# Tree outputs of a language-model tower: node banks copied under the token's path, levels weighed once per tile

## The chip, the cores and the metric

The program runs on one core of one Trainium2 chip. The metric is the device time of one execution in microseconds: the median of 3 runs is 4446.63 us (4446.29 to 4447.47). The five engines of a core run side by side and wait for each other through semaphores: TensorE (PE; PEld is its weight load), VectorE (DVE), ScalarE (ACT), GpSimd (POOL) and the sync engine (SP). TensorE writes into PSUM, eight banks of 512 f32 a partition; DVE and ACT read PSUM, GpSimd doesn't.

## The reference

A tower of four layers over 2 x 1024 tokens of width 64: an embedding, then attention and feed-forward parts that are each added to h. The change is in the feed-forward part of the first layer, a binary tree of 255 nodes (depth 7, eight levels). A token walks from the root to a leaf; each node has its own 64 x 64 matrix.

```
current = 0                                   # for each token
for _ in range(DEPTH + 1):
    score = x . w1s[current] + b1s[current]
    current = current * 2 + (score > 0) + 1   # left or right child
path_weights = gelu(abs(scores))              # one weight a level
out = sum over the 8 levels: path_weights[l] * (x @ w2s[node_l] + b2s[node_l])
```

So a token uses one node of each level. The kernel multiplies every token by all node matrices and keeps the eight products on its path.

## The kernel before

Tokens stand as 16 tiles of 128, a token a partition. Stages follow each other with a barrier between; no engine starts the next stage before all have ended this one.

`tree_gates` computes the scores of all nodes for all tokens (`logits`), turns them into 0/1 (`right`, L1001), and builds `mask` level by level: 1 for a node on the token's path, else 0 (L1005 to L1010). ACT takes Abs and Gelu of the scores meanwhile (L973, L975), and DVE multiplies them in (L1012): `gates[token, node]` is the path weight on the path and 0 elsewhere. The bias part is added to h there. The node matrices are split into three bf16 parts beside this.

`tree_outputs` is the stage of the change. For each tile TensorE makes 32 banks; a bank holds 8 nodes of 64 columns, as three bf16 matmuls of 128 x 512 (L1083 to L1086). Before it writes a bank again it waits until the one that stood there eight banks earlier has been used. Each bank is weighed by the gates and added up:

- ACT weighs 10 banks a tile into a ring of 5 buffers (`by_act`), as 8 activations of 64 columns, with the gate as scale (L1104).
- DVE weighs 22 (L1147), a product of the PSUM bank with the gates, each spread over 64 columns: 8 into a ring of 4 buffers for GpSimd (`handed`), 14 for itself; it adds its own up in `acc_v` (L1132, 13 adds).
- GpSimd adds the 10 of ACT and the 8 of DVE into `acc` (L1172, L1176: 17 adds of 128 x 512), each after the one before.
- At a tile's end DVE waits for GpSimd's last add, adds `acc` to `acc_v` (L1155), sums the 8 nodes' columns (L1157) and adds that to h (L1161). Then it begins the next tile.

Nothing plans the order: each engine goes through its own instructions in the order of the text, in a loop over pairs of tiles. No DMA runs in this stage.

Of the kernel before, what the change touches and what calls it, by code (L numbers as in the profile page):

```python
# [16 lines left out]
U32 = mybir.dt.uint32  # L17
ALU = mybir.AluOpType
# [3 lines left out]
P = 128  # L22
# [831 lines left out]
def tree_ffn(nc, m, d):  # L854

    with Stage(nc, "tree") as s:
        own = {"gates": s.sb("gates", [P, NT, NODES]), "x": s.sb("x", [P, 2, T], BF16),
               "w": s.sb("w", [P, 3, NODES * D], BF16)}
        tree_gates(nc, m, own, d)
        tree_outputs(nc, m, own)


def tree_gates(nc, m, own, d):

    h, ident, xT, mask, x_parts, w_parts = (  # L870
        m["h"], m["ident"], m["xT"], own["gates"], own["x"], own["w"])
    with Stage(nc, "gate") as s:
        w1 = s.sb("w1", [D + 1, NODES])
        logits = s.sb("logits", [P, NT, NODES])
        right = s.sb("right", [P, NT, NODES], BF16)
# [106 lines left out]
        def _(v):  # L982
# [19 lines left out]
            step(v.memset(mask[:, :, NODES - 1:NODES], 0.0))  # L1002
            v.memset(mask[:, :, 0:1], 1.0).then_inc(gates_ready, 1)
            v.wait_ge(gates_ready, 1)
            for level in range(TREE_DEPTH):  # L1005
                n = 2 ** level
                here = slice(n - 1, 2 * n - 1)
                kids = mask[:, :, 2 * n - 1:4 * n - 1].rearrange("p t (k c) -> p t k c", c=2)
                step(v.tensor_tensor(kids[:, :, :, 1], mask[:, :, here], right[:, :, here], ALU.mult))
                step(v.tensor_tensor(kids[:, :, :, 0], mask[:, :, here], kids[:, :, :, 1], ALU.subtract))  # L1010
            v.wait_ge(gelu_kept, 1)
# [11 lines left out]
def tree_outputs(nc, m, own):  # L1023

    h, gates, x_parts, w_parts = m["h"], own["gates"], own["x"], own["w"]
    WIDE = NODES_PER_BANK * D
    PER = NODE_CHUNKS
    BY_ACT = [c for c in range(PER) if c % 3 == 1 and c < PER - 3]  # L1030
    BY_VECTOR = [c for c in range(PER) if c not in BY_ACT]
    VECTOR = [c for c in BY_VECTOR if c % 3 == 2 or c >= PER - 8]
    POOL = [c for c in range(PER) if c not in VECTOR]
    HANDED = [c for c in POOL if c in BY_VECTOR]
    OWN = len(VECTOR) - 1
    HANDED_RING, ACT_RING = 4, 5
    assert len(HANDED) % HANDED_RING == 0 and len(BY_ACT) % ACT_RING == 0

    def used(t, order, chunks, c, ring):


        n = chunks.index(c) - ring
        return (t if n < 0 else t + 1) * len(order) + (order.index(chunks[n]) + 1)

    with Stage(nc, "treeo") as s:
        x_now = s.sb("x_now", [P, 2, 2, P], BF16)
        handed = s.sb("handed", [P, HANDED_RING, WIDE])
        by_act = s.sb("by_act", [P, ACT_RING, WIDE])
        mine = s.sb("mine", [P, 2, WIDE])
        acc = s.sb("acc", [P, WIDE])  # L1050
        acc_v = s.sb("acc_v", [P, WIDE])
        out = s.sb("out", [P, D])
        act_spare = s.sb("act_spare", [P, 2])
        ps = [s.ps(f"ps{k}", [P, 512]) for k in range(BANKS)]
        names = ["x_kept", "bank_made", "weighed", "act_weighed", "added", "mine_added", "fold_step", "act_step"]
        x_kept, bank_made, weighed, act_weighed, added, mine_added, fold_step, act_step = [s.sem(n) for n in names]


        block = s.block()
        ALL = list(range(PER))  # L1060

        def is_weighed(engine, t, c):

            order, sem = (BY_ACT, act_weighed) if c in BY_ACT else (BY_VECTOR, weighed)
            engine.wait_ge(sem, (t + 1) * len(order) + (order.index(c) + 1))

        def product(c):

            if c in BY_ACT:
                return by_act[:, BY_ACT.index(c) % ACT_RING, :]  # L1070
            return handed[:, HANDED.index(c) % HANDED_RING, :]

        @block.tensor
        def _(pe):
            with pe.Fori(0, NT // 2) as i:
                for par in range(2):
                    t = i * 2 + par
                    pe.wait_ge(x_kept, t + 1)
                    for c in range(PER):
                        before = ALL[c - BANKS]  # L1080
                        order, sem = (BY_ACT, act_weighed) if before in BY_ACT else (BY_VECTOR, weighed)
                        pe.wait_ge(sem, used(t, order, ALL, c, BANKS))
                        for k in range(3):  # L1083
                            mm = pe.matmul(ps[c % BANKS][:, :], x_now[:, par, k // 2, :],  # L1084
                                           w_parts[:, k, c * WIDE:(c + 1) * WIDE], start=(k == 0), stop=(k == 2))
                        mm.then_inc(bank_made, 1)  # L1086

        @block.scalar
        def _(a):
# [6 lines left out]
            def weigh(t):  # L1096
                for c in BY_ACT:
                    n = BY_ACT.index(c)
                    a.wait_ge(bank_made, t * PER + (c + 1))
                    a.wait_ge(added, used(t, POOL, BY_ACT, c, ACT_RING))  # L1100
# [13 lines left out]
            weigh(NT - 2)  # L1114
            weigh(NT - 1)

        @block.vector
        def _(v):
            def nodes(ap):
                return ap.rearrange("p (n o) -> p n o", o=D)  # L1120

            v.engine_nop().then_inc(weighed, len(BY_VECTOR))
            with v.Fori(0, NT // 2) as i:
                for par in range(2):
                    t = i * 2 + par

                    def add_own(n):

                        is_weighed(v, t, VECTOR[n])
                        if n > 1:  # L1130
                            v.wait_ge(mine_added, i * (2 * OWN) + (par * OWN + n - 1))
                        v.tensor_tensor(acc_v[:, :], acc_v[:, :], mine[:, n % 2, :], ALU.add).then_inc(mine_added, 1)  # L1132

                    pending = []
                    for c in BY_VECTOR:
                        gate = gates[:, bass.ds(t, 1), c * NODES_PER_BANK:(c + 1) * NODES_PER_BANK]
                        gate = gate.rearrange("p t n -> p (t n)").unsqueeze(2).broadcast_to([P, NODES_PER_BANK, D])
                        v.wait_ge(bank_made, t * PER + (c + 1))
                        if c in VECTOR:
                            n = VECTOR.index(c)  # L1140
                            if n > 2:
                                v.wait_ge(mine_added, i * (2 * OWN) + (par * OWN + n - 2))
                            dst = acc_v[:, :] if n == 0 else mine[:, n % 2, :]
                        else:
                            v.wait_ge(added, used(t, POOL, HANDED, c, HANDED_RING))
                            dst = product(c)
                        v.tensor_tensor(nodes(dst), nodes(ps[c % BANKS][:, :]), gate, ALU.mult).then_inc(weighed, 1)  # L1147
                        while pending:
                            add_own(pending.pop())
                        if c in VECTOR and n > 0:  # L1150
                            pending.append(n)
                    add_own(pending.pop())
                    v.wait_ge(added, (t + 2) * len(POOL))
                    v.wait_ge(mine_added, (i * 2 + (par + 1)) * OWN)
                    v.tensor_tensor(acc_v[:, :], acc_v[:, :], acc[:, :], ALU.add).then_inc(fold_step, 1)  # L1155
                    v.wait_ge(fold_step, i * 6 + (par * 3 + 1))
                    v.tensor_reduce(out[:, :], acc_v[:, :].rearrange("p (n o) -> p o n", o=D), AX.X,  # L1157
                                    ALU.add).then_inc(fold_step, 1)
                    v.wait_ge(fold_step, i * 6 + (par * 3 + 2))
                    now = h[:, bass.ds(t, 1), :].rearrange("p t c -> p (t c)")  # L1160
                    v.tensor_tensor(now, now, out[:, :], ALU.add).then_inc(fold_step, 1)  # L1161
                    v.wait_ge(fold_step, i * 6 + (par * 3 + 3))

        @block.gpsimd
        def _(g):
            g.engine_nop().then_inc(added, len(POOL))
            with g.Fori(0, NT // 2) as i:
                for par in range(2):
                    t = i * 2 + par
                    is_weighed(g, t, POOL[0])  # L1170
                    is_weighed(g, t, POOL[1])
                    g.tensor_tensor(acc[:, :], product(POOL[0]), product(POOL[1]), ALU.add).then_inc(added, 2)  # L1172
                    for n in range(2, len(POOL)):
                        is_weighed(g, t, POOL[n])
                        g.wait_ge(added, (t + 1) * len(POOL) + n)
                        g.tensor_tensor(acc[:, :], acc[:, :], product(POOL[n]), ALU.add).then_inc(added, 1)  # L1176
# [2090 lines left out]
def layouts(i):  # L3267
# [11 lines left out]
    a["tree_w1"] = cat([w1s, np.zeros((D + 1, 1), np.float32)], 1)  # L3279
# [65 lines left out]
```

## Time and profile before

| | us |
|---|---|
| median of 3 runs | 4446.63 |
| the profiled execution, whole time | 4447.79 |
| its span, first to last instruction | 4446.0 |
| tree outputs, first matmul to the next stage's first operation | 473.64 to 980.86 |

Shares of the span: PE 79%, DVE 73%, ACT 42%, POOL 42%. The mean granted clock of TensorE is 0.788 of 2.4 GHz. These are means over nine stages with different limits; a change in one is read from that stage's window. A group of instructions has a line, engine, operation, tile out<-in with its shape, its count, its busy time and the mean of one, then the idle time of the engine ahead of it and what ended it. An add of GpSimd or DVE can be longer than its work, since the record counts time in which it is held up at SBUF.

### The profile page before, as it was taken

To read this page: it belongs to the slowest core of one execution; us is meant where nothing else is said; L and a number is where in the kernel's file an instruction comes from. 1 tells how busy PE (TensorE), PEld (TensorE's weight loads), DVE (VectorE), ACT (ScalarE), POOL (GpSimd) and SP (SyncE) were. 2 spreads that over 40 slices of the span, in tenths; PEclk is the share of its full clock that TensorE was granted. 3 is DMA by queue.
4 is the path that set the end of the run, shared out by engine and by line. 5 is a ranking of instruction groups with operands and counts; after the bars stand their busy time and mean duration, and the time that the engine had idled before them with its cause. 6 is when DMAs were issued, how large, how long until landed. Compare 5 with 4: busy or idle time off the path is not lost. (4 is left out here: it accounts for less than half of the span.)

```text
span 4446.0 us, 49693 instructions
## 1 busy us (share of the span) xinstructions
PE 3514.1 (79%) x13870; PEld 2082.9 (47%) x13871; DVE 3251.3 (73%) x7629; ACT 1872.7 (42%) x4058; POOL 1879.7 (42%) x1391
## 2 busy tenths in 40 slices
PE   4554777665889999899999998977358888888676
PEld 2223323233444444455444444545347766677564
DVE  5985888875999999334999942248888888888255
ACT  3864655541245454343555553321024434444311
POOL 0000588861277777461777775000023333333200
PEclk7785788875999999899999998986665555555555
DMA  0002000001122232110222231000000000000000
GB/s 24 0 0 66 13 1 1 1 6 46 38 66 69 67 81 71 37 46 19 74 75 76 73 80 36 1 6 20 13 2 0 0 0 0 0 0 0 4 7 10
DMA packets 68808, 125.68 MB, mean 28 GB/s; under 512 B 31156, under 2 KB 32886, under 8 KB 66936
## 3 DMA queue, kind: packets, MB, share of 16 engines
q0 software_dynamic: 32768, 67.17, 6.0%
q1 hardware_dynamic: 35832, 56.18, 4.5%
q8 instruction: 76, 1.25, 0.1%
q14 instruction: 132, 1.08, 0.1%
HBM read 122.75 MB, written 0.52 MB: 28 GB/s over the span
## 5 line engine op out<-in xcount | busy, mean ns | idle before, releaser
L2511 POOL DMA_INDIRECT pkm_got<-in_pk_rows,pkm_rows x1024 | 1084.4, 1059 | 614.4 <-issue 312.1
L2039 POOL TENSOR_TENSOR gat_e<-gat_e,gat_cnt 128x2048 f32<-128x2048 f32 x64 | 351.5, 5493 | 1046.0 <-DVE gat_e L2063 1046.0
L2805 ACT ACTIVATE pkm_e_now<-pkm_ps_l 128x512 f32<-128x512 f32 x512 | 305.6, 597 | 608.0 <-PE pkm_ps_l L2596 549.5
L2596 PE MATMUL pkm_ps_l<-pkm_simT,pkm_pick 128*128 128x512 f32 x1024 | 543.4, 613 | 1.3 <-DVE pkm_y_now L3157 0.7
L1986 PE MATMUL gat_ps_a<-graph_feat,gat_turned 128*128 128x5 f32 x2048 | 431.0, 339 | 133.1 <-ACT gat_turned L2023 133.1
L2572 PE MATMUL pkm_ps_kv<-pkm_w_now,pkm_table 128*128 128x512 f32 x1024 | 527.7, 597 | 2.1 <-DVE pkm_w_now L3135 2.1
L1986 PEld LDWEIGHTS gat_ps_a<-graph_feat,gat_turned 128*128 128x128 f32 x2048 | 431.5, 315 | 161.0 <-ACT gat_turned L2023 160.2
L1084 PE MATMUL treeo_ps<-tree_w,treeo_x_now 128*128 128x512 bf16 x1536 | 370.1, 405 | 127.5 <-DVE treeo_handed L1147 115.3
L3135 DVE SCALAR_TENSOR_TENSOR pkm_w_now<-pkm_ps_m,pkm_e_now 128x512 f32<-128x512 f32 x512 | 348.7, 681 | 113.0 <-PE pkm_ps_kv L2572 99.9
L1104 ACT ACTIVATE treeo_by_act<-treeo_ps,tree_gates 128x64 f32<-128x64 f32 x1280 | 279.5, 332 | 206.4 <-PE treeo_ps L1084 175.5
L3148 DVE TENSOR_REDUCE pkm_mx<-pkm_ps_m 128x1 f32<-128x128 f32 (+7 forms) x128 | 97.0, 758 | 350.9 <-PE pkm_ps_m L2638 350.9
L2023 ACT COPY gat_turned<-gat_ps_t 128x512 f32<-128x512 f32 x256 | 147.5, 583 | 435.2 <-PE gat_ps_t L1972 435.2
L2786 ACT ACTIVATE pkm_got<-pkm_got,pkm_weight 128x128 f32<-128x128 f32 x1024 | 325.1, 393 | 1.8 <-DMA pkm_got<-in_pk_rows,pkm_rows 1.5
L1084 PEld LDWEIGHTS treeo_ps<-tree_w,treeo_x_now 128*128 128x128 bf16 x1536 | 155.5, 103 | 341.8 <-DVE treeo_handed L1147 122.7
L2572 PEld LDWEIGHTS pkm_ps_kv<-pkm_w_now,pkm_table 128*128 128x128 f32 x1024 | 196.2, 192 | 171.2 <-issue 136.7
L2596 PEld LDWEIGHTS pkm_ps_l<-pkm_simT,pkm_pick 128*128 128x128 f32 x1024 | 181.1, 193 | 169.3 <-issue 144.5
L1972 PE MATMUL gat_ps_t<-ident,gat_e 128*128 128x128 f32 x1024 | 238.9, 394 | 9.0 <-POOL gat_e L2039 9.0
L1172 POOL TENSOR_TENSOR treeo_acc<-treeo_handed,treeo_by_act 128x512 f32<-128x512 f32 x16 | 20.3, 1266 | 530.0 <-DVE treeo_acc_v L1147 474.4
L824 PE MATMUL field_ps<-field_bell,field_amp 128*128 128x512 f32 x256 | 125.4, 653 | 140.8 <-DVE field_amp L772 140.8
L1176 POOL TENSOR_TENSOR treeo_acc<-treeo_acc,treeo_by_act 128x512 f32<-128x512 f32 x144 | 224.9, 1562 | 11.4 <-ACT treeo_by_act L1104 0.2
L2600 PE MATMUL pkm_ps_m<-pkm_rankT,pkm_pick_sign 128*128 128x512 bf16 x512 | 196.3, 383 | 19.0 <-DVE pkm_w_now L3135 18.4
L2132 DVE CUSTOM_DVE_ANT_0 gat_seen<-graph_a_src,gat_work 128x2048 f32<-128x2048 f32 x64 | 209.4, 3272 | 1.5
(658 smaller groups left out, 6731.0 us busy)
## 6 DMA issues: line engine op xcount, KB each, us to landing
pkm_table<-in_pk_table SPq DMA_DIRECT2D x128, 256.0 KB, 2.7
pkm_got<-in_pk_rows,pkm_rows POOLq DMA_INDIRECT x1024
gate_raw<-in_tree_w SPq DMA_DIRECT2D x16, 512.0 KB, 8.4
pkm_pick<-in_pk_pick SPq DMA_DIRECT2D x1, 2048.0 KB
conv_ids<-in_ids SPq DMA_DIRECT2D x2, 512.0 KB, 6.0
emb_pos<-in_positions SPq DMA_DIRECT2D x1, 1024.0 KB
keys_src<-in_edges SPq DMA_DIRECT2D x1, 1024.0 KB
keys_dst<-in_edges SPq DMA_DIRECT2D x1, 1024.0 KB
```

Source lines behind the costliest of these rows:

```text
L1084: mm = pe.matmul(ps[c % BANKS][:, :], x_now[:, par, k // 2, :], w_parts[:, k, c * WIDE:(c + 1) * WIDE], start=(k == 0), stop=(k == 2))
L1104: last = a.activation(by_act[:, n % ACT_RING, k * D:k * D + D], ps[c % BANKS][:, k * D:k * D + D], ACT.Copy, scale=gate)
L1176: g.tensor_tensor(acc[:, :], acc[:, :], product(POOL[n]), ALU.add).then_inc(added, 1)
L1972: mm = pe.transpose(ps_t[q % 2][:, j, :], e1[:, hd, c:c + P], ident[:, :])
L1986: mm = pe.matmul(ps_as[r][:, hd * 8:hd * 8 + GE + 1], turned[:, q % 2, j, :], feat[:, u, hd, :], start=(u == 0), stop=(u == NT - 1))
L2039: g.tensor_tensor(e1[:, hd, :], e2[:, hd % 2, :], cnt[:, r, :], ALU.mult).then_inc(weighted, 1)
L2511: g.indirect_dma_start(got[:, q % GOT_RING, k, :], None, d["pk_rows"], bass.IndirectOffsetOnAxis(ap=rows[:, r, i, k:k + 1].bitcast(U32), a ...
L2572: pe.matmul(ps_kv[:, seg % 2, :], table[:, n // PIECE % RING, n % PIECE, :], w_now[:, n % 2, :], start=(c == 0), stop=(c == CHUNKS - 1)).t ...
L2596: pe.matmul(ps_l[:, n % 2, :], pick[:, c, :], simT[:, u % 2, hh, :], start=True, stop=True).then_inc(l_made, 1)
L2786: op = a.activation(got[:, slot, k, :], got[:, slot, k, :], ACT.Copy, scale=weight[:, g % 2, 2 * t + hh, k:k + 1])
L2805: a.activation(e_now[:, n % 2, :], ps_l[:, n % 2, :], ACT.Exp).then_inc(exp_done, 1)
L3135: v.scalar_tensor_tensor(w_now[:, n % 2, :], ps_m[:, n % 2, :], RANK_BASE, e_now[:, n % 2, :], ALU.is_gt, ALU.mult).then_inc(w_done, 1)
```

## The change

The nodes move by one: node 0 becomes an empty column (zero weights and bias, mask 0) and the root is node 1, so a level begins at a power of two, and from level 4 on each level fills whole banks: banks 2 and 3, 4 to 7, 8 to 15, 16 to 31. Banks 0 and 1 hold the levels 0 to 3.

- In `tree_gates`, `right` uses the memory of a new tile `path` (U16), and the finished 0/1 mask is copied into `path` ahead of the product with the Gelu: `v.tensor_copy(path, mask)`.
- In `tree_outputs`, for levels 4 to 7 DVE doesn't weigh: it copies a bank under the path as predicate onto its level's buffer `chosen` (8 x 64 columns; a column is written where the predicate isn't zero). As a token has one node a level, each buffer holds in the end one nonzero row of 64, unweighed.
- Banks 0 and 1 are weighed by DVE as before, into `short`. Four banks a tile (2, 22, 9 and 29) are weighed by ACT as before.
- GpSimd does nothing until a tile's 28 DVE banks are done; then it folds and weighs, adds to h, and clears `chosen` for the tile after next. `chosen`, `short` and `by_act` exist twice, for even and odd tiles.
- DVE sums the gates of each of the four levels once, ahead of the first tile (`level_gate`).
- TensorE's banks come in the order 16, 0, 17, 1, 18, 2, ...: the deepest level alternates with the others. The loops of DVE and GpSimd are written out for all 16 tiles; TensorE's and ACT's stay loops.

The core of the diff (`tree_outputs`, new lines; removed ones are those quoted by the program above):

```diff
+    ORDER = [c for pair in zip(range(PER // 2, PER), range(PER // 2)) for c in pair]
+    BY_ACT = [ORDER[n] for n in (5, 12, 19, 26)]
+    BY_VECTOR = [c for c in ORDER if c not in BY_ACT]
+    SELECT = 4
+            for k in range(SELECT):          # DVE, ahead of the first tile
+                n = 16 << k
+                last = v.tensor_reduce(level_gate[:, :, k], gates[:, :, n:2 * n], AX.X, ALU.add)
+            for t in range(NT):
+                par = t % 2
+                v.wait_ge(cleared, t + 1)
+                for c in BY_VECTOR:
...
+                    v.wait_ge(bank_made, t * PER + (at + 1))
+                    same = [n for n, b in enumerate(BY_VECTOR[:BY_VECTOR.index(c)]) if b > 1 and level(b) == level(c)]
+                    if c > 1 and same:
+                        v.wait_ge(weighed, (t + 1) * len(BY_VECTOR) + (same[-1] + 1))
+                    if c < 2:
+                        out = short[:, par, c, :].rearrange("p (n o) -> p n o", o=D)
+                        v.tensor_tensor(out, bank, spread(gates), ALU.mult).then_inc(weighed, 1)
+                    else:
+                        v.copy_predicated(chosen[:, par, level(c), :, :], spread(path), bank).then_inc(weighed, 1)
+                # GpSimd, per tile; step() waits for the instruction before
+                g.wait_ge(weighed, (t + 2) * len(BY_VECTOR))
+                wide = chosen[:, par, :, :, :]
+                step(g.tensor_tensor(part[:, :], short[:, par, 0, :], short[:, par, 1, :], ALU.add))
+                step(g.tensor_tensor(half[:, :, :, :], wide[:, :, 0:4, :], wide[:, :, 4:8, :], ALU.add))
+                g.wait_ge(act_weighed, (t + 2) * len(BY_ACT))
+                for n in range(len(BY_ACT)):
+                    step(g.tensor_tensor(part[:, :], part[:, :], by_act[:, par, n, :], ALU.add))
+                g.memset(wide, 0.0).then_inc(cleared, 1)
+                step(g.tensor_tensor(half[:, :, 0:2, :], half[:, :, 0:2, :], half[:, :, 2:4, :], ALU.add))
+                step(g.tensor_tensor(half[:, :, 0, :], half[:, :, 0, :], half[:, :, 1, :], ALU.add))
+                gate = level_gate[:, t, :]
+                step(g.tensor_tensor(half[:, :, 0, :], half[:, :, 0, :],
+                                     gate.unsqueeze(2).broadcast_to([P, SELECT, D]), ALU.mult))
+                step(g.tensor_tensor(part[:, 0:256], part[:, 0:256], part[:, 256:512], ALU.add))
+                four = part[:, 0:256].rearrange("p (k o) -> p k o", o=D)
+                step(g.tensor_tensor(four, four, half[:, :, 0, :], ALU.add))
+                step(g.tensor_tensor(part[:, 0:128], part[:, 0:128], part[:, 128:256], ALU.add))
+                step(g.tensor_tensor(part[:, 0:64], part[:, 0:64], part[:, 64:128], ALU.add))
+                step(g.tensor_tensor(h[:, t, :], h[:, t, :], part[:, 0:64], ALU.add))
```

## Rows read from the trace of the kernel before

**Rows 1.** Grouped lines of 473 to 985: busy us, mean ns, then idle before.

```profile
L1084 PE MATMUL treeo_ps<-tree_w,treeo_x_now 128*128 128x512 bf16 x1536 | 370.1, 405 | 127.5 <-DVE treeo_handed L1147 115.3 <-DVE treeo_mine L1147 7.3 <-ACT treeo_x_now L1093 4.5
...
L1176 POOL TENSOR_TENSOR treeo_acc<-treeo_acc,treeo_by_act 128x512 f32<-128x512 f32 x144 | 224.9, 1562 | 11.4 <-ACT treeo_by_act L1104 0.2
L1132 DVE TENSOR_TENSOR treeo_acc_v<-treeo_acc_v,treeo_mine 128x512 f32<-128x512 f32 x208 | 194.0, 933 | 0.6
...
L1147 DVE TENSOR_TENSOR treeo_mine<-treeo_ps,tree_gates 128x512 f32<-128x512 f32 x208 | 141.2, 683 | 14.4 <-DVE treeo_acc_v L1132 2.3 <-PE treeo_ps L1084 1.6
```

**Rows 2.** Line 1157, the fold: ns min/median/max, first and last start.

```profile
L1157 DVE TENSOR_REDUCE treeo_out<-treeo_acc_v x16: 1010/1011/1012, 507.4 to 978.5; 128x64 f32<-128x512 f32 x16
```

**Rows 3.** Waits of 473 to 985: who for whom, us, times, longest.

```profile
PE treeo_ps L1084 <- DVE treeo_handed L1147: 115.3, 15, 9.1
...
DVE treeo_acc_v L1155 <- POOL treeo_acc L1176: 44.1, 16, 3.9
```

**Rows 4.** Windows: length, busy (count) of five engines, granted clock, DMA share, GB/s.

```profile
640.00:656.00 16.00, 16.00 (x76) 7.28 (x75) 15.43 (x24) 12.25 (x56) 15.29 (x10) 1.00 0.01 2
...
667.00:671.00 4.00, 3.82 (x10) 1.35 (x11) 4.00 (x7) 0.00 (x0) 3.44 (x3) 0.50 0.00 0
...
1300.00:1600.00 300.00, 284.32 (x1013) 134.38 (x1011) 281.91 (x1241) 149.13 (x367) 219.70 (x199) 0.99 0.26 70
```

**Rows 5.** Timeline inside one tile: start us, length us, engine, line [idle before].

```profile
641.16 1.75 ACT L1104 ACTIVATE treeo_by_act<-treeo_ps,tree_gates 128x64 f32<-128x64 f32 x8 [0.19 <-PE treeo_ps L1084]
...
646.99 0.31 ACT L1104 ACTIVATE treeo_by_act<-treeo_ps,tree_gates 128x64 f32<-128x64 f32 x1 [0.19 <-PE treeo_ps L1084]
...
640.45 0.68 DVE L1147 TENSOR_TENSOR treeo_mine<-treeo_ps,tree_gates 128x512 f32<-128x512 f32 x1
641.05 0.67 DVE L1147 TENSOR_TENSOR treeo_handed<-treeo_ps,tree_gates 128x512 f32<-128x512 f32 x1
```

**Rows 6.** Timeline of GpSimd and DVE, end and start of a tile.

```profile
653.71 0.93 DVE L1132 TENSOR_TENSOR treeo_acc_v<-treeo_acc_v,treeo_mine 128x512 f32<-128x512 f32 x1
654.78 0.69 DVE L1147 TENSOR_TENSOR treeo_mine<-treeo_ps,tree_gates 128x512 f32<-128x512 f32 x1
...
663.59 0.69 DVE L1155 TENSOR_TENSOR treeo_acc_v<-treeo_acc_v,treeo_acc 128x512 f32<-128x512 f32 x1 [3.93 <-POOL treeo_acc L1176]
664.32 1.01 DVE L1157 TENSOR_REDUCE treeo_out<-treeo_acc_v 128x64 f32<-128x512 f32 x1
...
667.40 1.26 POOL L1172 TENSOR_TENSOR treeo_acc<-treeo_handed,treeo_by_act 128x512 f32<-128x512 f32 x1 [3.94 <-DVE treeo_handed L1147]
...
667.63 0.68 DVE L1147 TENSOR_TENSOR treeo_handed<-treeo_ps,tree_gates 128x512 f32<-128x512 f32 x1
...
668.74 1.26 POOL L1176 TENSOR_TENSOR treeo_acc<-treeo_acc,treeo_handed 128x512 f32<-128x512 f32 x1
...
669.43 1.13 DVE L1132 TENSOR_TENSOR treeo_acc_v<-treeo_acc_v,treeo_mine 128x512 f32<-128x512 f32 x1
```

**Rows 7.** GpSimd's other sizes: ns min/median/max, first and last start.

```profile
L2039 POOL TENSOR_TENSOR gat_e<-gat_e,gat_cnt x64: 4513/4552/6539, 3265.3 to 4165.9; 128x2048 f32<-128x2048 f32 x64
...
L2494 POOL MEMSET pkm_kT<- x1: 6919/6919/6919, 1054.2 to 1054.2; 64x8192 f32 x1
```

**Rows 8.** Grouped lines of the gate stage on DVE, 405 to 424.

```profile
L1012 DVE TENSOR_TENSOR tree_gates<-tree_gates,gate_logits 128x4096 f32<-128x4096 f32 x1 | 4.4, 4425 | 2.7 <-ACT gate_logits L975 2.7
L1001 DVE TENSOR_SCALAR gate_right<-gate_logits 128x4096 bf16<-128x4096 f32 x1 | 2.3, 2294 | 5.8 <-ACT gate_logits L967 5.8
```

**Rows 9.** TensorE's first matmuls of the stage; a reduce of 2048 elsewhere.

```profile
473.64 11.61 PE L1084 MATMUL treeo_ps<-tree_w,treeo_x_now 128*128 128x512 bf16 x43 [4.48 <-ACT treeo_x_now L1093]
...
L1540 DVE TENSOR_REDUCE wav_norm<-wav_square x1: 2285/2285/2285, 4295.8 to 4295.8; 128x32 f32<-128x2048 f32 x1
```

**Rows 10.** Timeline at the stage's end: last write of h, next stage.

```profile
979.70 0.22 DVE L1161 TENSOR_TENSOR h<-h,treeo_out 128x64 f32 x1
...
980.86 1.22 DVE L108 TENSOR_REDUCE lnret_mean<-h 128x16 f32<-128x1024 f32 x1 [0.94 <-PEq L47]
```

More of the change, by code:

```diff
@@ L17 @@
 U32 = mybir.dt.uint32
+U16 = mybir.dt.uint16
 ALU = mybir.AluOpType
@@ L862, in tree_ffn @@
         own = {"gates": s.sb("gates", [P, NT, NODES]), "x": s.sb("x", [P, 2, T], BF16),
-               "w": s.sb("w", [P, 3, NODES * D], BF16)}
+               "w": s.sb("w", [P, 3, NODES * D], BF16),
+               "path": s.sb("path", [P, NT, NODES], U16)}
         tree_gates(nc, m, own, d)
@@ L868, in tree_gates @@
 def tree_gates(nc, m, own, d):
-    h, ident, xT, mask, x_parts, w_parts = (
-        m["h"], m["ident"], m["xT"], own["gates"], own["x"], own["w"])
+    h, ident, xT, mask, path, x_parts, w_parts = (
+        m["h"], m["ident"], m["xT"], own["gates"], own["path"], own["x"], own["w"])
     with Stage(nc, "gate") as s:
@@ L874, in tree_gates @@
         logits = s.sb("logits", [P, NT, NODES])
-        right = s.sb("right", [P, NT, NODES], BF16)
+        right = path[:, :, :].bitcast(BF16)
         rest = s.sb("rest", [D, T])
@@ L1001, in _ @@
             step(v.tensor_scalar(right[:, :, :], logits[:, :, :], 0.0, None, ALU.is_gt))
-            step(v.memset(mask[:, :, NODES - 1:NODES], 0.0))
-            v.memset(mask[:, :, 0:1], 1.0).then_inc(gates_ready, 1)
+            step(v.memset(mask[:, :, 0:1], 0.0))
+            v.memset(mask[:, :, 1:2], 1.0).then_inc(gates_ready, 1)
             v.wait_ge(gates_ready, 1)
@@ L1006, in _ @@
                 n = 2 ** level
-                here = slice(n - 1, 2 * n - 1)
-                kids = mask[:, :, 2 * n - 1:4 * n - 1].rearrange("p t (k c) -> p t k c", c=2)
+                here = slice(n, 2 * n)
+                kids = mask[:, :, 2 * n:4 * n].rearrange("p t (k c) -> p t k c", c=2)
                 step(v.tensor_tensor(kids[:, :, :, 1], mask[:, :, here], right[:, :, here], ALU.mult))
                 step(v.tensor_tensor(kids[:, :, :, 0], mask[:, :, here], kids[:, :, :, 1], ALU.subtract))
+            v.tensor_copy(path[:, :, :], mask[:, :, :])
             v.wait_ge(gelu_kept, 1)
@@ L1023, in tree_outputs @@
 def tree_outputs(nc, m, own):
-    h, gates, x_parts, w_parts = m["h"], own["gates"], own["x"], own["w"]
+    h, gates, path, x_parts, w_parts = m["h"], own["gates"], own["path"], own["x"], own["w"]
     WIDE = NODES_PER_BANK * D
     PER = NODE_CHUNKS
[L1030 to L1043, printed above, removed]
+    ORDER = [c for pair in zip(range(PER // 2, PER), range(PER // 2)) for c in pair]
+    BY_ACT = [ORDER[n] for n in (5, 12, 19, 26)]
+    BY_VECTOR = [c for c in ORDER if c not in BY_ACT]
@@ L1045, in tree_outputs, with level, used @@
+    SELECT = 4
+    STEPS = 10 + len(BY_ACT)
+    def level(c):
+        return next(k for k in range(SELECT) if c < 4 << k)
+    def used(t, order, n):
+        return (t if n < BANKS else t + 1) * len(order) + (order.index(ORDER[n - BANKS]) + 1)
     with Stage(nc, "treeo") as s:
         x_now = s.sb("x_now", [P, 2, 2, P], BF16)
[L1047 to L1050, printed above, removed]
@@ L1051, in tree_outputs @@
-        acc_v = s.sb("acc_v", [P, WIDE])
-        out = s.sb("out", [P, D])
+        chosen = s.sb("chosen", [P, 2, SELECT, NODES_PER_BANK, D])
+        short = s.sb("short", [P, 2, 2, WIDE])
+        by_act = s.sb("by_act", [P, 2, len(BY_ACT), WIDE])
+        level_gate = s.sb("level_gate", [P, NT, SELECT])
+        half = s.sb("half", [P, SELECT, 4, D])
+        part = s.sb("part", [P, WIDE])
         act_spare = s.sb("act_spare", [P, 2])
         ps = [s.ps(f"ps{k}", [P, 512]) for k in range(BANKS)]
-        names = ["x_kept", "bank_made", "weighed", "act_weighed", "added", "mine_added", "fold_step", "act_step"]
@@ L1056, in tree_outputs @@
-        x_kept, bank_made, weighed, act_weighed, added, mine_added, fold_step, act_step = [s.sem(n) for n in names]
+        names = ["x_kept", "bank_made", "weighed", "act_weighed", "cleared", "gates_summed", "pool_step", "act_step"]
+        x_kept, bank_made, weighed, act_weighed, cleared, gates_summed, pool_step, act_step = [s.sem(n) for n in names]
         block = s.block()
[L1060 to L1071, printed above, removed]
         @block.tensor
@@ L1078, in _ @@
                     pe.wait_ge(x_kept, t + 1)
-                    for c in range(PER):
-                        before = ALL[c - BANKS]
+                    for n, c in enumerate(ORDER):
+                        before = ORDER[n - BANKS]
                         order, sem = (BY_ACT, act_weighed) if before in BY_ACT else (BY_VECTOR, weighed)
-                        pe.wait_ge(sem, used(t, order, ALL, c, BANKS))
+                        pe.wait_ge(sem, used(t, order, n))
                         for k in range(3):
-                            mm = pe.matmul(ps[c % BANKS][:, :], x_now[:, par, k // 2, :],
+                            mm = pe.matmul(ps[n % BANKS][:, :], x_now[:, par, k // 2, :],
                                            w_parts[:, k, c * WIDE:(c + 1) * WIDE], start=(k == 0), stop=(k == 2))
@@ L1094, in _, with weigh @@
             a.copy(x_now[:, 1, :, :], x_parts[:, :, P:2 * P]).then_inc(x_kept, 1)
[L1096 to L1100, printed above, removed]
+            def weigh(t, par):
+                a.wait_ge(cleared, t + 1)
+                for n, c in enumerate(BY_ACT):
+                    at = ORDER.index(c)
+                    a.wait_ge(bank_made, t * PER + (at + 1))
                     for k in range(NODES_PER_BANK):
@@ L1103, in weigh @@
                         gate = gates[:, bass.ds(t, 1), node:node + 1].rearrange("p t n -> p (t n)")
-                        last = a.activation(by_act[:, n % ACT_RING, k * D:k * D + D],
-                                            ps[c % BANKS][:, k * D:k * D + D], ACT.Copy, scale=gate)
+                        last = a.activation(by_act[:, par, n, k * D:k * D + D],
+                                            ps[at % BANKS][:, k * D:k * D + D], ACT.Copy, scale=gate)
                     last.then_inc(act_weighed, 1)
@@ L1109, in _ @@
                 for par in range(2):
-                    weigh(i * 2 + par)
+                    weigh(i * 2 + par, par)
                     a.wait_ge(bank_made, (i * 2 + (par + 1)) * PER)
@@ L1113, in _ @@
                            ).then_inc(x_kept, 1)
-            weigh(NT - 2)
-            weigh(NT - 1)
+            weigh(NT - 2, 0)
+            weigh(NT - 1, 1)
         @block.vector
         def _(v):
-            def nodes(ap):
-                return ap.rearrange("p (n o) -> p n o", o=D)
             v.engine_nop().then_inc(weighed, len(BY_VECTOR))
[L1123 to L1162, printed above, removed]
@@ new lines, in _, with spread @@
+            for k in range(SELECT):
+                n = 16 << k
+                last = v.tensor_reduce(level_gate[:, :, k], gates[:, :, n:2 * n], AX.X, ALU.add)
+            last.then_inc(gates_summed, 1)
+            for t in range(NT):
+                par = t % 2
+                v.wait_ge(cleared, t + 1)
+                for c in BY_VECTOR:
+                    cols = slice(c * NODES_PER_BANK, (c + 1) * NODES_PER_BANK)
+                    at = ORDER.index(c)
+                    bank = ps[at % BANKS][:, :].rearrange("p (n o) -> p n o", o=D)
+                    def spread(ap):
+                        return ap[:, t, cols].unsqueeze(2).broadcast_to([P, NODES_PER_BANK, D])
+                    v.wait_ge(bank_made, t * PER + (at + 1))
[7 more added lines that the diff above has]
+                        v.copy_predicated(chosen[:, par, level(c), :, :], spread(path), bank).then_inc(weighed, 1)
@@ L1164, in _ @@
         @block.gpsimd
         def _(g):
[L1166 to L1176, printed above, removed]
+            g.memset(chosen[:, 0, :, :, :], 0.0).then_inc(cleared, 1)
@@ new lines, in _, with step @@
+            g.memset(chosen[:, 1, :, :, :], 0.0).then_inc(cleared, 1)
+            g.wait_ge(gates_summed, 1)
+            for t in range(NT):
+                par = t % 2
+                steps = 0
+                def step(ins):
+                    nonlocal steps
+                    steps += 1
+                    ins.then_inc(pool_step, 1)
+                    g.wait_ge(pool_step, t * STEPS + steps)
+                g.wait_ge(weighed, (t + 2) * len(BY_VECTOR))
[17 more added lines that the diff above has]
+                step(g.tensor_tensor(h[:, t, :], h[:, t, :], part[:, 0:64], ALU.add))
+                assert steps == STEPS
```

6 lines of the change are left out of this document (3 added, 3 removed).

## The prediction

> **What bounds the kernel now.** The change touches one stage, tree outputs, with a last edit in the stage ahead of it. I read the grouped lines of that stage first [rows 1]: TensorE 370 us busy, GpSimd's adds 1562 ns each, DVE's adds (L1132) 933 ns against 683 ns for its products (L1147). The once-per-tile fold then gives the period: 16 of them from 507.4 to 978.5, so 471.1 / 15 = 31.4 us a tile [rows 2]. The waits say what ends last there [rows 3]: at each tile's end TensorE stands 115.3 us in all (15 times, 7.7 us each) behind DVE's first product of the next tile, because DVE itself stood 44.1 us (16 times, 2.8 us each) for GpSimd's running sum before it could fold. So a tile is: TensorE fills, the two adding engines come behind, fold, restart. The windows show the restart's second price [rows 4]: in mid-tile the granted clock is 1.00 (2.4 GHz); after the standstill it is 0.50 (1.2 GHz) for about 4 us.
>
> TensorE's own pace is read in mid-tile. ACT takes every third bank and there waits each time for TensorE, 0.2 us; its groups start at 641.16 and 646.99 with two between [rows 5], so 5.83 us for 9 banks, which is 27 matmuls: 0.216 us each, 0.648 us a bank, 20.7 us for a tile's 32 banks. That is 10.7 us below the period, the room that the change can use.
>
> **The change part by part.**
>
> *Taken away.* DVE's 13 adds of 0.93 us a tile, the three fold steps, GpSimd's 17 adds a tile, and with them the tile-end standstill: DVE no longer waits for GpSimd inside a tile, and has a second set of buffers before it does.
>
> *DVE, per tile.* 28 of 32 banks: 2 products and 26 predicated copies. No predicated copy runs in this trace. The nearest row is L1147, which also streams 512 f32 from PSUM with one spread operand from SBUF and writes 512 f32: it takes 0.68 us and the next one starts 0.60 us after it (640.45, 641.05) [rows 5]. I take 0.60: 28 x 0.60 = 16.8 us. A copy also waits for the last copy onto its level's buffer. As the order alternates the deep level with the others, that is mostly the one before the last, already done; in four places a tile, where ACT takes the bank between, it is the neighbour. Such a pair starts 0.73 us apart (L1155 to L1157) [rows 6]: 4 x 0.13 = 0.5 us. DVE: 17.3 us, 3.4 us under TensorE. Below 0.60 a copy gains nothing, since TensorE sets the pace; above, it costs nothing up to (20.7 - 1.2 - 0.5) / 26 = 0.73 us. The upper ends are a copy that shares a port (about 1.07) and one that takes two passes (1.13); both are rivals.
>
> *ACT.* Four banks of 8 activations, 1.75 us plus 0.2 us [rows 5]: 7.8 us a tile, from ten banks before. Hidden.
>
> *GpSimd, per tile.* Fifteen steps. Its add of 512 takes 1.26 us with only products beside it [rows 6], one of 2048 takes 4.51 us at least [rows 7]: 2.12 ns an element and 0.18 us fixed. So 512: 1.26; 1024: 2.34; 256: 0.72; 128: 0.45; 64: 0.31. A memset of 8192 takes 6.92 us [rows 7], a quarter of it 1.73; with a start of 0.1 I take 1.82 us for 2048. One add of 1024, six of 512 (the two shorts, four of ACT's, one level fold), four of 256, one of 128, two of 64, one memset: 2.34 + 7.56 + 2.88 + 0.45 + 0.62 + 1.82 = 15.7 us. Each waits for the one before: from 667.40 + 1.26 to 668.74 is 0.08 us [rows 6], so 1.3 us; together 17.0 us. That lies beside the next tile (20.7 us) in all tiles but the last. At the mean price under contention (1562 for 1266) the 15.7 become 19.4 and the sum 20.7 us, just TensorE's pace. The buffers of tile t are cleared some 11 us into its fold, when tile t + 1 is half done, so neither DVE nor ACT waits at tile t + 2.
>
> Would the copies hold up GpSimd? A product, with PSUM and one SBUF operand, runs 0.68 us at 667.63 inside a GpSimd add of 1.26 us, and neither is longer; the DVE add at 669.43, with two SBUF operands, starts inside the next GpSimd add and takes 1.13 us [rows 6]. The Trainium skill (SBUF — State Buffer, section "Who interferes with whom") says the same: one SBUF input outside the two-port modes doesn't contend, two inputs do, and the loser blocks for the whole instruction; the trace agrees with both halves. By that rule all hangs on whether a predicated copy also reads its old destination. Nothing here shows it; that is the port rival below.
>
> *The gate stage.* One copy of 4096 elements, f32 to U16, ahead of the product L1012. Nearest: L1001, 4096 f32 to bf16, 2.29 us; the dearest is the two-operand L1012, 4.43 us [rows 8]. DVE idles 2.7 us there for ACT's Gelu, which covers 2.29 and leaves 1.7 us of 4.43. I take 0. The shifted node order and the zero column at the front change no shape.
>
> *Start.* Four gate sums over 3840 elements; a reduce of 2048 takes 2.29 us [rows 9], so some 4.3 us on DVE from the stage's first instructions, about 0.7 us ahead of TensorE's 473.64. The first copy comes at 477.2, when TensorE at the low clock (1.28 us a bank) has made three of its eight banks. GpSimd's first clear (1.82 us) is done by then. Nothing on the path. The slow first matmuls remain: the first 43 take 11.61 us [rows 9], at 0.216 they would take 9.3: 2.3 us.
>
> *End.* Before, h was written 0.22 us after 979.70 and the next stage began at 980.86: 0.94 us for the barrier [rows 10]. Now the last bank (0.8 us with its copy) is followed by GpSimd's whole 17.0 us, with nothing beside it.
>
> *The sum.* 473.64 + 2.3 + 16 x 20.73 (331.6) + 0.8 + 17.0 + 0.9 = 826.2, against 980.86: 154.6 us less. The clock must stay up for that: it does in 300 us of the key stage with TensorE 95% busy, 0.99 granted [rows 4]. The profiled execution took 4447.8 us in all, so 4293.2; the median of the timed runs, 4446.6, lies 1.2 us under it: **4292**.
>
> **The rivals.**
>
> *GpSimd sets the pace.* For it: its adds' mean is 1.56 [rows 1], and none of its rows has strided pieces of 64, a spread operand or a clear between adds. Against: 3.7 us of room. At 23 us a tile, with the first fold at 473.64 + 2.3 + 20.7 + 0.8 = 497.4: 497.4 + 368 + 0.9 = 866.3, gain 114.5: 4332.
>
> *The copy reads its destination through the port that GpSimd uses.* Then each of GpSimd's 14 reading steps holds up a copy. In the trace one GpSimd add and one contending DVE operation take turns: GpSimd's add rises from 1.26 to a mean of 1.56, and DVE's next operation starts 1.07 us after its contending add (653.71, 654.78) [rows 6] where 0.60 was the distance. Fourteen copies at 1.07 and fourteen operations at 0.60 are 23.4 us; if GpSimd shuts DVE out for all the 13.9 us that it reads, it is 31.2. Taking 28 with turns lost on both sides: 477.2 + 448 + 17.9 = 943, gain 38: 4410.
>
> *The copy makes two passes, slower than before.* A masked write that streams its 512 elements twice adds, at the 1.04 ns an element between the reduce of 2048 and L1147's 512, 0.53 us: 1.13 a copy. 26 x 1.13 + 1.2 + 0.5 = 31.1 us a tile; 477.2 + 498 + 17.9 = 993, which is 12 us later: 4460. It decides from (980.86 - 17.9 - 477.2) / 16 = 30.4 us a tile, a copy of 1.10 us. For it: the fold's strided reduce (L1157) takes 1.01 us for 512 [rows 2], so DVE has operations near half speed, and the old value has to be kept somehow. Against: every other row of 512 with one SBUF and one PSUM operand is at 0.68.
>
> *The change doesn't lift the bound:* the clock falls or another wait returns at each tile, and the stage stays within 9 us of 507. For it only that the standstill has two causes now; against, both are taken out.
>
> **How the numbers follow.** TensorE paces: 0.76, 4284 to 4300 (the fold at 15 to 19 us, the copy in the gate stage up to 1.7, a matmul at 0.213 to 0.218). GpSimd paces: 0.10. Shared port: 0.06. Two passes: 0.06. No change: 0.02. The range that holds 8 in 10 takes in the first case and most of the second: 4282 to 4340. Within 0.2% is 8.9 us, about what this kernel's runs can tell from no change; faster 0.92, same 0.02, slower 0.06.
>
> **What would show it.** Right: TensorE without gaps at tile ends and at 1.00 from the first tile to the last; the copies 0.60 us apart when behind and otherwise waiting for TensorE; GpSimd about 17 us busy in each 20.7 and idle before each fold; 17 us of GpSimd alone ahead of the next stage, which begins near 826. Wrong: a copy above 0.73 us, DVE starting each tile on GpSimd's clear, GpSimd without idle time, or the granted clock at 0.50 inside the stage.

## The result, and the profile after

| | before | after | ratio, 95% interval |
|---|---|---|---|
| median, us | 4446.46 (4 runs) | 4290.35 (4 runs, 4288.27 to 4291.91) | 0.9647, 0.9635 to 0.9659 |
| span of the profiled execution | 4446.0 | 4286.8 | |
| tree outputs, first matmul to the next stage | 473.64 to 980.86: 507.2 | 473.75 to 826.03: 352.3 | |
| period of a tile | 31.4 | 20.7 | |

The forecast was 4292. The stage is 154.9 us shorter; the span lost 159.2. The other 4.3 us aren't shown to belong to any edit: outside this stage the profiled executions of this study lie between 3934.5 us (this one) and 3945.3 (e9), with 3938.8 in the kernel before and 3944.7 in the changed kernel when it ran once more. So the comparisons below go by stage lengths, read from one profile each, and whole times stand beside them.

The grouped lines of the stage after the change, which answer to [rows 1]; then the period, from the first step of GpSimd's fold, which answers to [rows 2]; then the waits, which answer to [rows 3]:

```profile
L1070 PE MATMUL treeo_ps<-tree_w,treeo_x_now 128*128 128x512 bf16 x1536 | 333.9, 381 | 4.5 <-ACT treeo_x_now L1079 4.5
L1129 DVE COPY_PREDICATED treeo_chosen<-tree_path,treeo_ps 128x512 f32<-128x512 uint16 x416 | 278.8, 733 | 35.7 <-PE treeo_ps L1070 35.7
...
L1152 POOL TENSOR_TENSOR treeo_part<-treeo_part,treeo_by_act 128x512 f32<-128x512 f32 x64 | 81.4, 1272 | 5.0
...
L1127 DVE TENSOR_TENSOR treeo_short<-treeo_ps,tree_gates 128x512 f32<-128x512 f32 x32 | 21.8, 683 | 0.0
```

```profile
L1148 POOL TENSOR_TENSOR treeo_part<-treeo_short x16: 1261/1268/1272, 497.8 to 808.6; 128x512 f32<-128x512 f32 x16
```

```profile
POOL treeo_part L1148 <- DVE treeo_chosen L1129: 82.6, 16, 21.4
DVE treeo_chosen L1129 <- PE treeo_ps L1070: 35.7, 64, 0.6
...
PE treeo_ps L1070 <- ACT treeo_x_now L1079: 4.5, 1, 4.5
```

TensorE now waits 4.5 us in the whole stage, once, for its first input; the 115.3 us behind DVE are gone. The wait of 82.6 us is GpSimd's, for a tile's last copy: 21.4 of it before the first fold, then about 4.1 at each tile, the room it has left. DVE waits 35.7 us for TensorE: it comes after TensorE, not before. The period is (808.6 - 497.8) / 15 = 20.72 us.

Windows of the same run, columns as in [rows 4]: the start, the steady part, the end:

```profile
473.75:478.00 4.25, 4.25 (x11) 1.46 (x12) 4.25 (x5) 0.17 (x1) 2.60 (x2) 0.50 0.00 0
...
482.00:807.00 325.00, 325.00 (x1507) 147.35 (x1506) 289.75 (x440) 115.57 (x518) 234.60 (x225) 1.00 0.00 0
807.00:826.00 19.00, 0.65 (x3) 0.10 (x1) 1.41 (x3) 0.01 (x1) 15.53 (x15) 0.65 0.00 0
```

For 325 us TensorE is never idle and the granted clock is 1.00; 0.50 stands only in the first 4 us. The timeline of the end, beside [rows 10], and of the edit in the gate stage, beside [rows 8]:

```profile
808.55 1.26 POOL L1148 TENSOR_TENSOR treeo_part<-treeo_short 128x512 f32<-128x512 f32 x1 [4.08 <-DVE treeo_chosen L1129]
...
824.76 0.32 POOL L1164 TENSOR_TENSOR h<-h,treeo_part 128x64 f32<-128x64 f32 x1
...
826.03 1.22 DVE L109 TENSOR_REDUCE lnret_mean<-h 128x16 f32<-128x1024 f32 x1 [17.62 <-PEq L48]
```

```profile
416.79 2.29 DVE L1013 CAST tree_path<-tree_gates 128x4096 uint16<-128x4096 f32 x1
419.44 4.42 DVE L1015 TENSOR_TENSOR tree_gates<-tree_gates,gate_logits 128x4096 f32<-128x4096 f32 x1 [0.36 <-ACT gate_logits L977]
```

GpSimd's last fold stands alone from 808.55 to 825.08. The new copy into the predicate tile takes 2.29 us, and DVE still waits 0.36 us for ACT's Gelu behind it, where it waited 2.7.

### The profile page after: what moved, and what is told of

It is laid out like the page before. It is cut to its first block and busy times, and to the rows that moved or that the text cites. A ratio compares the mean times of both kernels' runs of the same rounds, so it can differ in the third digit from the quotient of the medians.

```text
span 4286.8 us, 46127 instructions
## 1 busy us (share of the span) xinstructions
PE 3475.2 (81%) x13870; PEld 2074.9 (48%) x13871; DVE 3121.5 (73%) x7474; ACT 1704.0 (40%) x3290; POOL 1701.2 (40%) x1361
## 5 line engine op out<-in xcount | busy, mean ns | idle before, releaser
L1070 PE MATMUL treeo_ps<-tree_w,treeo_x_now 128*128 128x512 bf16 x1536 | 333.9, 381 | 4.5 <-ACT treeo_x_now L1079 4.5
L1129 DVE COPY_PREDICATED treeo_chosen<-tree_path,treeo_ps 128x512 f32<-128x512 uint16 x416 | 278.8, 733 | 35.7 <-PE treeo_ps L1070 35.7
L1961 PEld LDWEIGHTS gat_ps_t<-ident,gat_e 128*128 128x128 f32 x1024 | 203.1, 231 | 9.1 <-POOL gat_e L2028 9.1
L1996 ACT ACTIVATE gat_e<-gat_seen,gat_bias 128x2048 f32<-128x2048 f32 x64 | 128.3, 2004 | 152.9 <-DVE gat_bias L2128 152.9
```

What stands on the lines that cost most here:

```text
L1070: mm = pe.matmul(ps[n % BANKS][:, :], x_now[:, par, k // 2, :], w_parts[:, k, c * WIDE:(c + 1) * WIDE], start=(k == 0), stop=(k == 2))
L1129: v.copy_predicated(chosen[:, par, level(c), :, :], spread(path), bank).then_inc(weighed, 1)
L1961: mm = pe.transpose(ps_t[q % 2][:, j, :], e1[:, hd, c:c + P], ident[:, :])
```

## The experiments

The theory: TensorE sets the pace; a copy costs DVE 0.61 us; GpSimd's fold is hidden as long as there are two sets of buffers. The first rival came from the profile itself: 26 copies at a mean of 733 ns and two products at 683 are 20.4 us, almost the period, so DVE could be the pace just as well.

The stage goes from TensorE's first matmul to the next stage's first operation; the period is taken over 15 tiles, in e5, e6 and e7 over 14. e2 to e6 and e8 are one execution each.

| run | edit | stage, us | period, us |
|---|---|---|---|
| changed kernel | | 352.3 | 20.72 |
| e1 | all banks on DVE | 345.7 | 20.72 |
| e3 | e1, two of three matmuls | 327.3 | 19.50 |
| e4 | two of three matmuls | 309.1 | 18.03 |
| e2 | one set of buffers | 500.9 | 30.61 |
| e5 | kernel before, fold moved later | 464.4 | 28.46 |
| e6 | last fold on DVE | 344.5 | 20.72 |
| e7 | e1 and e6 | 340.6 | 20.72 |
| e8 | plain order of banks | 375.0 | 22.08 |

**What is a copy's price, and who sets the pace?** Three runs.

```diff
 # e1_all_dve (ACT's weighing and GpSimd's adds of it go with it)
-    BY_ACT = [ORDER[n] for n in (5, 12, 19, 26)]
+    BY_ACT = []
 # e4_two_parts (stop moves to k == 1); e3_all_dve_two_parts has both edits
-                        for k in range(3):
+                        for k in range(2):
```

> DVE takes all 32 banks of a tile (30 copies, 2 products); ACT weighs none, so GpSimd's four adds of ACT's banks are gone too. Theory (TensorE sets the pace, a copy costs DVE 0.61 us start to start): 32 x 0.61 = 19.5 us, still under TensorE's 20.7, so the tile period stays 20.7 us, TensorE doesn't stand, and only the last fold is shorter, by 5.3 us: about 4285 us. Rival (DVE already sets the pace: 26 copies at the mean of 0.733 us and 2 products at 0.683 are 20.4 us a tile, as much as the period): 30 x 0.733 + 1.4 = 23.4 us a tile, 43 us more less 5.3: about 4328 us.

> As the run with all banks on DVE, and TensorE makes two of the three bf16 parts (the third product, the finest part of the sum, is left out of the result): 13.8 us a tile on TensorE at full clock, so DVE is the only bound and its period is the price of 30 copies and 2 products. Theory: 0.61 each, 19.5 us a tile, stage about 20 us shorter than with three parts. Rival (0.733 each): 23.4 us a tile, same as with three parts.

> The changed kernel with two of the three bf16 parts (the finest part of the product is left out of the result); TensorE 13.8 us a tile. Theory (TensorE sets the pace): the period falls to what comes next, DVE's 17.3 us (28 x 0.60 and four neighbour waits) or GpSimd's 17.1 us of fold, so about 17.4 us a tile, 53 us off the stage: about 4237 us; TensorE then stands behind DVE. Rival (DVE sets the pace already): no change, 4290 us.

e1: the period stays at 20.72 us with four more copies on DVE. The median is 4292.2 us (ratio 0.9654, 0.9637 to 0.967), not to be told from the changed kernel; the stage is 6.6 us shorter, 5.4 of it the four adds gone from the last fold. The rest lies in TensorE's first microseconds, as a window of e1 and one of the changed kernel show:

```profile
477.46:478.46 1.00, 1.00 (x5) 0.44 (x4) 1.00 (x1) 0.00 (x0) 0.26 (x1) 0.84 0.00 0
```

```profile
477.75:478.75 1.00, 1.00 (x5) 0.34 (x3) 1.00 (x3) 0.00 (x0) 0.00 (x0) 0.75 0.00 0
```

The granted clock rose from 0.50 in the third microsecond of matmuls in e1, in the fifth in the changed kernel, in e7 (which has e1's edit) in the fifth too. That is a difference between executions, not the edit's; it makes about 1.3 us here.

e3 takes TensorE off the path: DVE is never idle there, and the stage is 18.4 us shorter than e1's (about 20 expected). The first step of the fold, then timelines of DVE and of GpSimd in it:

```profile
L1132 POOL TENSOR_TENSOR treeo_part<-treeo_short x16: 1261/1272/1272, 499.8 to 792.3; 128x512 f32<-128x512 f32 x16
```

```profile
599.37 17.92 DVE L1113 COPY_PREDICATED treeo_chosen<-tree_path,treeo_ps 128x512 f32<-128x512 uint16 x29
617.07 0.79 DVE L1111 TENSOR_TENSOR treeo_short<-treeo_ps,tree_gates 128x512 f32<-128x512 f32 x1
617.67 0.83 DVE L1113 COPY_PREDICATED treeo_chosen<-tree_path,treeo_ps 128x512 f32<-128x512 uint16 x1
```

```profile
608.26 0.32 POOL L1147 TENSOR_TENSOR h<-h,treeo_part 128x64 f32<-128x64 f32 x1
616.83 1.27 POOL L1132 TENSOR_TENSOR treeo_part<-treeo_short 128x512 f32<-128x512 f32 x1 [8.25 <-DVE treeo_chosen L1113]
```

Two shorter windows of the same copies, the first beside GpSimd's fold, the second behind it:

```profile
599.37 5.13 DVE L1113 COPY_PREDICATED treeo_chosen<-tree_path,treeo_ps 128x512 f32<-128x512 uint16 x8
```

```profile
608.56 5.08 DVE L1113 COPY_PREDICATED treeo_chosen<-tree_path,treeo_ps 128x512 f32<-128x512 uint16 x8
```

(792.3 - 499.8) / 15 = 19.50 us for 32 operations: 0.609 each; 29 copies from 599.37 to 617.07 are 0.610 each. So copies start 0.61 us apart although each is recorded with 0.79 on average: the record of one reaches into the next. Count times mean is no pace. GpSimd folds until 608.6 in this stretch and is idle until 616.8; eight copies take 5.1 us in either part; the copy takes nothing from GpSimd, whose adds of 512 are 1.27 us long as with products alone beside them. The Trainium skill (SBUF — State Buffer, section "Who interferes with whom") says that a DVE instruction with at most one SBUF input, outside the two-port modes, doesn't contend with GpSimd. Here the copy behaves as such an instruction: its predicate is the one input, and its old destination doesn't act as another.

e4: the first step of the fold and the wait that it shows.

```profile
L1148 POOL TENSOR_TENSOR treeo_part<-treeo_short x16: 1261/1268/1274, 495.6 to 766.0; 128x512 f32<-128x512 f32 x16
```

```profile
PEld treeo_ps L1070 <- DVE treeo_chosen L1129: 186.9, 402, 0.6
```

(766.0 - 495.6) / 15 = 18.03 us: the pace falls to DVE, as the theory has it, and TensorE's weight loads stand behind copies. The whole time was 4250.9 us, not the 4237 expected: 18.03 is 0.6 more than the 17.4 of the sum, which makes 10 of the 14 us over 16 tiles; the order of the banks tells more of it below. The other 4 lie outside the stage, within the spread there.

**Is it the overlap or the cheaper work?** Each without the other.

```diff
 # e2_one_set: par in DVE and GpSimd (ACT's buffer index likewise 0), the wait in DVE and ACT
-                par = t % 2
+                par = 0
-                v.wait_ge(cleared, t + 1)
+                v.wait_ge(cleared, t + 2)
 # e5_old_fold_later: the kernel before, sums held twice
+                    if c == FOLD_AFTER and t > 0:      # FOLD_AFTER = 12
+                        fold(t - 1)
```

> The changed kernel with one set of buffers instead of two: DVE and ACT begin a tile only when GpSimd has cleared the tile before. Theory (the second set is what keeps GpSimd's fold off the path): DVE stands 11 us at each tile's end, until the clear; TensorE fills its eight banks and stands about 6.6 us, and falls to the low clock as it did before the change; period 28 to 29 us, 115 to 126 us longer: about 4410 us, most of the gain given back. Rival (the gain came from the cheaper work on DVE and GpSimd alone, and the overlap matters little): under 4330 us.

> The kernel before, with its sums (acc, acc_v) held twice and DVE's fold of a tile moved behind bank 12 of the next, so that no engine waits at a tile's end; all products and adds as before, loops of DVE and GpSimd written out. Theory (the standstill is a small part; DVE's 22 products at 0.60, 13 adds and fold are about 28 us a tile, GpSimd's 17 adds at 1.26 to 1.6 us and 0.08 between are 23 to 28.5): period 28 to 29 us instead of 31.4, 38 to 54 us less: about 4400 us. Rival (the standstill at the tile's end with its fall of the clock was the whole loss): period near TensorE's 20.7 us, about 4290 us.

e2 gives nearly everything back: 4446.1 us, and 6.3 us of the stage's 154.9 are left. Its timeline at one tile's end, then a window of TensorE's restart:

```profile
592.77 1.26 POOL L1148 TENSOR_TENSOR treeo_part<-treeo_short 128x512 f32<-128x512 f32 x1 [13.93 <-DVE treeo_chosen L1129]
...
601.88 1.80 POOL L1153 MEMSET treeo_chosen<- 128x2048 f32 x1
...
603.72 0.74 DVE L1129 COPY_PREDICATED treeo_chosen<-tree_path,treeo_ps 128x512 f32<-128x512 uint16 x1 [11.09 <-POOL treeo_chosen L1153]
...
604.51 20.77 PE L1070 MATMUL treeo_ps<-tree_w,treeo_x_now 128*128 128x512 bf16 x85 [7.48 <-DVE treeo_chosen L1129]
...
622.61 0.41 ACT L1098 COPY treeo_x_now<-tree_x 128x256 bf16 x1 [1.50 <-PE treeo_ps L1070]
623.39 1.26 POOL L1148 TENSOR_TENSOR treeo_part<-treeo_short 128x512 f32<-128x512 f32 x1 [14.04 <-DVE treeo_chosen L1129]
```

```profile
604.51:609.00 4.49, 4.49 (x11) 1.60 (x12) 4.39 (x8) 1.15 (x6) 3.97 (x7) 0.50 0.00 0
```

From 592.77 GpSimd folds, its clear ends at 603.7, and the first copy follows (11.1 us of waiting for the clear). TensorE restarts only when that copy has freed a bank (604.51, after 7.5 us), runs its first 11 matmuls at 0.43 us each, the granted clock at 0.50, and needs 18.1 us for the 24 banks that are not yet made: ACT's copy, which waits for the last of them, starts at 622.61. 10.9 + 0.8 + 18.1 + 0.8 = 30.6 us. I had put 28 to 29: TensorE's 20.7, 6.6 of standing, and so 0.7 to 1.7 for the slow stretch. It stood 7.5 us, and the slow stretch cost 2.4. The sign and the mechanism hold; the size was 2 us a tile too small.

e5 is the other half: no engine waits at a tile's end, but all products and adds are done. The folds of tiles 0, 14 and 15, what TensorE waits for, and a window:

```profile
514.84 1.03 DVE L1131 TENSOR_REDUCE treeo_out<-treeo_acc_v 128x64 f32<-128x512 f32 x1
...
913.24 1.05 DVE L1131 TENSOR_REDUCE treeo_out<-treeo_acc_v 128x64 f32<-128x512 f32 x1
...
936.56 1.01 DVE L1131 TENSOR_REDUCE treeo_out<-treeo_acc_v 128x64 f32<-128x512 f32 x1
```

```profile
PE treeo_ps L1085 <- DVE treeo_mine L1158: 41.2, 61, 2.0
PE treeo_ps L1085 <- DVE treeo_handed L1158: 34.6, 15, 2.3
```

```profile
520.00:900.00 380.00, 312.26 (x1291) 124.94 (x1289) 369.74 (x508) 235.86 (x1077) 348.73 (x228) 0.94 0.00 1
```

The last tile has no next tile to fold in, so its fold comes early; from tile 0 to tile 14 the period is (913.24 - 514.84) / 14 = 28.46 us. The whole time was 4402.0, as expected. DVE is busy 369.7 of 380 us and TensorE waits for it: with all products and adds to do, DVE is the pace, and GpSimd with 348.7 us is close behind.

So neither half brings the gain alone. Of the 10.7 us a tile, the moved fold takes 2.9 off the old kernel (31.4 to 28.5), and the cheaper work with one set of buffers 0.8 (31.4 to 30.6); the remaining 7 need both. e2 is not the old overlap with cheaper work, though: in it GpSimd's fold stands alone up to the clear, where in the kernel before its adds ran beside DVE's.

**The last fold.**

```diff
 # e6: GpSimd's loop ends at NT - 1; DVE folds the last tile behind its last copy
-            for t in range(NT):
+            for t in range(NT - 1):
```

> The changed kernel, only the last tile's fold is done by DVE (14 steps) instead of GpSimd. Theory: the end of the stage after the last copy falls from 17.1 us to about 8.2 us (1.23 for 1024, 0.7 for each of six of 512, 0.45 for four of 256, 0.3 for the rest), all else equal: about 4281.5 us. Rival (the end lies beside other work): no change.

> All banks on DVE, and DVE, idle by then, does the last tile's fold itself (10 steps, no clear). Theory: the fold that stands alone at the stage's end falls from 17.1 us on GpSimd to about 5.3 us on DVE (1024 at 1.23, 512 at 0.7, 256 at 0.45 us, each after the one before); the tile period stays 20.7: about 11.8 us less than the changed kernel, 4278.5 us. Rival (DVE sets the pace): 4316 us.

e6's stage is 7.8 us shorter (8.9 expected), e7's 11.7 (11.8 expected); e7's median is 4283.5 (4278.5 expected), ratio 0.9633 (0.9617 to 0.9649). To tell it from the changed kernel both ran again on one chip:

> The changed kernel once more, to stand beside the version with all banks on DVE and the last fold on DVE on one chip: about 4290 us, stage 352 us.

> All banks on DVE and the last tile's fold on DVE, beside the changed kernel on the same chip. Theory: stage 340.6 us instead of 352.3, so 11.7 us less than the changed kernel's run of this call, about 4279 us. Rival (the shorter stage is lost in the spread of the other stages' loads): same as the changed kernel.

The changed kernel 4288.3 us (ratio 0.9641, 0.9628 to 0.9655), the version with both edits 4278.0 (0.9623, 0.961 to 0.9636); stages 352.2 and 341.0. The medians are 10.3 us apart, the stages 11.2; the intervals of the whole times still overlap, so that it beats the changed kernel rests on the stage, read twice (e7, e9). It is the shortest version of this study that makes all three parts of the product.

**The order of the banks.**

```diff
-    ORDER = [c for pair in zip(range(PER // 2, PER), range(PER // 2)) for c in pair]
+    ORDER = list(range(PER))
 # BY_ACT keeps its places 5, 12, 19 and 26 in the order: now these banks
```

> The changed kernel with the banks in plain order 0 to 31, so that nearly every copy waits for its neighbour onto the same buffer. Theory (TensorE sets the pace): the waits cost DVE some 20 x 0.12 us more, 17.5 + 2.4 = 19.9 us a tile, still under 20.7, and sit in time in which DVE waits for TensorE anyway: no change of the stage (352 us), about 4290 us. Rival (the alternating order carries part of the gain): a stage longer by over 10 us.

Here the theory failed: 4317.3 us, stage 375.0, period (831.7 - 500.5) / 15 = 22.08. The period's row, DVE's timeline of a tile, and the wait:

```profile
L1148 POOL TENSOR_TENSOR treeo_part<-treeo_short x16: 1260/1272/1275, 500.5 to 831.7; 128x512 f32<-128x512 f32 x16
```

```profile
589.63 20.95 DVE L1129 COPY_PREDICATED treeo_chosen<-tree_path,treeo_ps 128x512 f32<-128x512 uint16 x26
610.48 1.27 DVE L1127 TENSOR_TENSOR treeo_short<-treeo_ps,tree_gates 128x512 f32<-128x512 f32 x2
```

```profile
PEld treeo_ps L1070 <- DVE treeo_chosen L1129: 80.8, 226, 0.9
```

The 26 copies of a tile take 610.48 - 589.63 = 20.85 us. Four are the first of their level and cost 0.61; that leaves 0.84 for each of the 22 that wait for their neighbour, 0.23 more than without, not the 0.12 that I took. With two products at 0.6 it is 22.1 us: DVE is the pace and TensorE stands behind it. So the alternating order is worth 22.7 us of the 155; it is what keeps DVE under TensorE.

e4 gives the price a second time, in the alternating order:

```profile
606.17 16.30 DVE L1129 COPY_PREDICATED treeo_chosen<-tree_path,treeo_ps 128x512 f32<-128x512 uint16 x25
622.36 0.67 DVE L1127 TENSOR_TENSOR treeo_short<-treeo_ps,tree_gates 128x512 f32<-128x512 f32 x1
```

These 25 copies take 16.19 us, 0.94 more than 25 x 0.61; four of them wait for their neighbour. Every copy that waits for its neighbour also writes the buffer that the neighbour wrote, so the runs don't tell which of the two costs the 0.23 us.

## Why the prediction was right

- *TensorE's pace.* 0.216 us a matmul from mid-tile, 20.73 a tile; measured 20.72, and e1 and e4 show that it is TensorE's: four more copies don't move it, a third fewer matmuls do.
- *The copy.* 0.60 taken from the product; measured 0.609 (e3). The two-pass and the shared-port rivals are gone with that row.
- *The neighbour waits.* This term was mis-sized: 4 x 0.13 from a pair of plain DVE operations [rows 6]; copies behind their neighbour cost 0.23 more each, so 0.9 us a tile. With 0.61 for 0.60 a copy, which adds 0.3, DVE takes 18.0 us instead of 17.3. That is the 0.6 by which e4 missed. It cost nothing here, because 18.0 is still under 20.7, but the limit for a copy was tighter than 0.73.
- *GpSimd.* 17.0 us forecast for the fold; from 808.55 to 825.08 it is 16.5. The line through two sizes [rows 5, 7] gave 0.72, 0.45 and 0.31 us for 256, 128 and 64 columns; measured 0.73, 0.45 and 0.32. It was nowhere the pace: 4.1 us idle a tile.
- *Start and end.* 112 matmuls took 26.55 us where 24.2 were due at full pace: 2.4 us against 2.3. The four gate sums took 4.33 us, the first copy came at 477.12 (forecast 477.2). Barrier 0.95 against 0.9. The next stage begins at 826.03; the sum said 826.2.
- *The gate stage.* Forecast 0; the copy took the cheaper bound, 2.29 us, inside the wait of 2.7.
- *The second set of buffers.* What the prediction left unsaid is how far the gain hangs on it: with one set 6.3 of the 154.9 us are left (e2).
- *What is luck.* The stage took 352.3 us where the sum has 352.6, and its terms were met one by one. That the whole time came within 1.7 us of 4292 is partly luck: outside the stage the profiled executions differ by up to 10.8 us.

None of the rivals was near: GpSimd had 4.1 us to spare, and copies and GpSimd's reads did not hold each other up (e3).

## What to carry to other kernels

Take the pace of an engine from a stretch in which it is shown to be waited for, not from busy time: here TensorE and DVE both looked busy for 20 us a tile, and only one was the pace. An independent DVE operation and one that waits for its neighbour have different prices; order the work so that the neighbour is never the one waited for. A fold that moves to an idle engine is free only while a second set of buffers lets it run beside the next tile; the last one is never free, so give it to the fastest engine that is idle by then.

## What the runs showed of the hardware

A predicated copy of 128 x 512 f32 from PSUM under a spread 16-bit predicate costs DVE about what a product costs: 0.61 us from start to start (e3) against 0.60 [rows 5], with GpSimd reading SBUF or not (eight copies in 5.13 and 5.08 us). A copy that waits for the copy just before it, onto the same buffer, costs 0.23 us more (e8, e4). Records of DVE overlap: in e3 they are 0.79 us long on average at a distance of 0.61. After 7.5 us of standing (e2) TensorE's first 11 matmuls ran at a granted clock of 0.50 (1.2 GHz), about 4.6 us; with no standstill, 325 us of the changed kernel went at 1.00 (2.4 GHz).
